# The dt chain behind the softplus goes from VectorE to GpSimd, its reciprocal to ScalarE, with a new order of the pieces

## The diff under test

VectorE keeps the first two instructions of the chain (v and |v|). The seven behind them leave it. GpSimd makes them in eight: w = 1 + u; (w - 1) and then minus u, which was one instruction; max(v, 0), which was joined with an addition; the product with the reciprocal; the sum; the difference; and `dta`. The reciprocal 1/w is no longer an instruction of VectorE but ScalarE's exp(-ln w), behind its logarithm, with a semaphore of its own. VectorE's first instruction of the next unit now waits until `dta` is made. All places in the tables are new, for every engine and the sync queue; the instructions of the other pieces are the same. The diff, cut to the chain and to the places of the pieces beside it:

```diff
...
     ln_ready = sem("ln_ready")
+    recip_ready = sem("recip_ready")
     dta_ready = sem("dta_ready")
...
         def softplus_ln(u):
             act.wait_ge(w_ready, u + 1)
             A(dt_ln[:], dt_w[:], ACT.Ln).then_inc(ln_ready, 1)
+            act.wait_ge(ln_ready, u + 1)
+            A(dt_r[:], dt_ln[:], ACT.Exp, scale=-1.0).then_inc(recip_ready, 1)
...
-             ((12.2, 28.7, 42.1, 64.8), softplus_exp),
+             ((12.2, 29.1, 42.7, 64.5), softplus_exp),
-             ((12.8, 30.1, 44.9, 67.6), softplus_ln),
+             ((12.9, 32.2, 43.4, 69.6), softplus_ln),
...
+        in_dt = Steps(dt_order)
+
+        def dt_sum(u):
+
+            pool.wait_ge(u_ready, u + 1)
+            POOL.tensor_scalar(dt_w[:], dt_u[:], 1.0, None, ALU.add).then_inc(w_ready, 1)
+            pool.wait_ge(w_ready, u + 1)
+            in_dt.add(POOL.tensor_scalar(dt_c[:], dt_w[:], -1.0, None, ALU.add))
+            in_dt.settle(pool)
+            in_dt.add(POOL.tensor_tensor(dt_c[:], dt_c[:], dt_u[:], ALU.subtract))
+            in_dt.add(POOL.tensor_scalar(dt_abs[:], dt_v[:], 0.0, None, ALU.max))
+
+        def dt_last(u):
+
+            of = u % DECAYS
+            if u:
+                bank_filled(pool, 1, "sums", u - 1)
+                bank_filled(pool, 0, "cs", u - 1)
+            pool.wait_ge(recip_ready, u + 1)
+            wait(pool, xdt_ready, G * (u - DECAYS + 1))
+            in_dt.settle(pool)
+            in_dt.add(POOL.tensor_tensor(dt_c[:], dt_c[:], dt_r[:], ALU.mult))
+            in_dt.add(POOL.tensor_tensor(dt[:, of, :], dt_abs[:], dt_ln[:], ALU.add))
+            in_dt.settle(pool)
+            in_dt.add(POOL.tensor_tensor(dt[:, of, :], dt[:, of, :], dt_c[:], ALU.subtract))
+            in_dt.settle(pool)
+            if u == 0:
+                pool.wait_ge(negA_ready, 1)
+            POOL.tensor_tensor(dta[:], dt[:, of, :].rearrange("p (b h) -> p b h", b=G).unsqueeze(2)
+                               .to_broadcast([P, G, 3, NH]), neg_A.unsqueeze(1).unsqueeze(1).to_broadcast([P, G, 3, NH]),
+                               ALU.mult).then_inc(dta_ready, 1)
...
-        run([((19.6, 40.3, 47.8, 57.4, 60.8, 66.7, 84.5, 87.9), inputs_of_tile),
-             ((39.7, 47.2, 56.8, 66.1, 75.3, 83.9, 91.3, 101.9), scale_state)])
+        run([((12.6, 29.5, 43.1, 66.9), dt_sum),
+             ((13.8, 34.0, 44.2, 70.3), dt_last),
+             ((30.6, 36.5, 48.1, 51.5, 55.9, 77.3, 83.5, 86.9), inputs_of_tile),
+             ((35.5, 47.2, 54.9, 65.9, 76.3, 82.5, 93.9, 100.5), scale_state)])
...
-        in_dt = Steps(dt_order)
-
         def dt_raw(u):
             if u == 0:
                 dve.wait_ge(row_spread, 1)
                 V.tensor_copy(of_heads_all[:], bank[:, 6, 2:2 + 2 * NH]).then_inc(row_copied, 1)
                 dve.wait_ge(row_copied, 1)
             bank_filled(dve, 1, "dt", u)
+            wait(dve, dta_ready, u)
             V.tensor_tensor(dt_v[:].rearrange("p (b h) -> p b h", b=G),
                             bank[:, 1, 0:GH].rearrange("p (b h) -> p b h", b=G),
                             repeat(dt_bias, G), ALU.add).then_inc(bank_read[1], 1)
             bank_taken(dve, 1, "dt", u)
             V.scalar_tensor_tensor(out=dt_abs[:], in0=dt_v[:], scalar=-1.0, in1=dt_v[:], op0=ALU.mult,
                                    op1=ALU.max).then_inc(v_ready, 1)
-
-        def dt_sum(u):
-
-            dve.wait_ge(u_ready, u + 1)
-            V.tensor_scalar(dt_w[:], dt_u[:], 1.0, None, ALU.add).then_inc(w_ready, 1)
-            dve.wait_ge(w_ready, u + 1)
-            in_dt.add(V.reciprocal(dt_r[:], dt_w[:]))
-            in_dt.add(V.scalar_tensor_tensor(out=dt_c[:], in0=dt_w[:], scalar=-1.0, in1=dt_u[:],
-                                             op0=ALU.add, op1=ALU.subtract))
-            in_dt.settle(dve)
-            in_dt.add(V.tensor_tensor(dt_c[:], dt_c[:], dt_r[:], ALU.mult))
-
-        def dt_last(u):
-
-            of = u % DECAYS
-            if u:
-                bank_filled(dve, 1, "sums", u - 1)
-                bank_filled(dve, 0, "cs", u - 1)
-            dve.wait_ge(ln_ready, u + 1)
-            wait(dve, xdt_ready, G * (u - DECAYS + 1))
-            in_dt.settle(dve)
-            in_dt.add(V.scalar_tensor_tensor(out=dt[:, of, :], in0=dt_v[:], scalar=0.0, in1=dt_ln[:],
-                                             op0=ALU.max, op1=ALU.add))
-            in_dt.settle(dve)
-            in_dt.add(V.tensor_tensor(dt[:, of, :], dt[:, of, :], dt_c[:], ALU.subtract))
-            in_dt.settle(dve)
-            dve.wait_ge(negA_ready, 1)
-            V.tensor_tensor(dta[:], dt[:, of, :].rearrange("p (b h) -> p b h", b=G).unsqueeze(2)
-                            .to_broadcast([P, G, 3, NH]), neg_A.unsqueeze(1).unsqueeze(1).to_broadcast([P, G, 3, NH]),
-                            ALU.mult).then_inc(dta_ready, 1)
...
-             ((12.5, 29.2, 43.7, 65.9), dt_sum),
-             ((13.7, 30.4, 46.0, 68.2), dt_last),
-             ((16.4, 36.7, 50.7, 74.4), split_sums),
+             ((17.7, 38.7, 54.5, 75.2), split_sums),
-             ((17.9, 33.5, 46.8, 69.3), tap((2, 3), 0)),
+             ((15.1, 32.4, 45.4, 65.8), tap((2, 3), 0)),
...
```

More of the change, by code:

```diff
@@ L36 @@
 UNITS = HALVES * QUADS
[L38 to L44, removed]
+FILL_AT = (100.6, 102.8, 103.1, 104.6, 105.6, 107.3, 107.6, 109.9, 110.5, 111.9, 114.4, 115.9, 116.7, 117.7,
+           118.9, 119.6, 120.2, 122.3, 122.6, 122.8, 123.9, 125.6, 127.2, 128.5)
+READ_AT = (104.1, 105.1, 106.0, 106.9, 109.1, 110.0, 110.9, 114.0, 115.4, 116.3, 117.3, 118.2, 119.1, 120.0,
+           120.9, 121.9, 122.3, 124.1, 125.7, 126.8, 127.9, 129.0, 130.2, 131.3)
+RAISE_AT = (103.0, 103.5, 104.5, 105.6, 106.4, 108.0, 109.5, 110.6, 113.9, 114.5, 116.2, 116.7, 118.0, 118.6,
+            119.5, 120.8)
+NEGATE_AT = (100.6,)
 AFTER_MAX = 3
@@ L120, in state_space_and_qkv @@
     USES_AT = (
[L121 to L132, removed]
+        {"xn": (7.8, 24.8, 39.7, 59.4),
+         "bc": (11.5, 29.6, 42.0, 60.9),
+         "cs": (15.4, 37.5, 48.1, 71.9),
+         "g": (55.5, 76.5, 93.9, 109.2),
+         "out": (57.5, 78.1, 95.4, 110.8),
+         "n2": (67.2, 84.9, 103.5, 118.4),
+         "qv": (69.3, 86.0, 105.9, 121.5)},
+        {"dt": (8.7, 27.4, 41.5, 62.4),
+         "x": (13.5, 30.6, 43.0, 66.2),
+         "sums": (17.0, 35.7, 51.0, 72.5),
+         "z": (23.2, 38.4, 56.1, 77.1),
+         "k": (70.0, 86.8, 106.7, 121.0)})
     number = [{(use, u): n for n, (_, use, u) in enumerate(sorted((at, use, u) for use, places in uses.items()
@@ L440, in load_qk @@
             sp.dma_start(keep["q"][:, :, of_q], q_pairs[:, :, of_q]).then_inc(q_loaded[v], 16)
[L442 to L446, removed]
+        run([((19.4, 40.4, 56.4, 80.2), build_segments),
+             ((31.4, 37.2, 43.3, 59.3, 61.6, 75.7, 84.3, 91.5), pad_inputs),
+             ((22.3, -34.9, -1.9, 29.4), late_loads),
+             ((71.2, 88.0, 107.8, 123.2), store_qk),
+             ((83.2, 93.9, 115.0, 128.0), load_qk)])
     def scalar(act, raised, negated):
@@ L624, in second_part @@
             nc.scalar.copy(qk_part[:, 1, :], qk_rest[:]).then_inc(part1_ready, 1)
-        run([((8.8, 25.5, 36.6, 58.6), modulate),
-             ((19.4, -7.6, 25.4, 56.7), other_rstd),
+        run([((8.8, 24.8, 39.6, 59.8), modulate),
+             ((22.0, -7.6, 25.4, 56.7), other_rstd),
              ((10.5, -19.3, 13.7, 45.0), negate_A),
-             ((13.6, 31.9, 42.8, 65.0), copy_channels(0, 'bc', slice(2, 4))),
-             ((12.2, 28.7, 42.1, 64.8), softplus_exp),
-             ((15.4, 30.5, 46.2, 67.7), copy_channels(1, 'x', slice(0, 2))),
-             ((12.8, 30.1, 44.9, 67.6), softplus_ln),
[L633 to L648, removed]
@@ new lines, in scalar @@
+             ((13.6, 30.8, 43.8, 63.1), copy_channels(0, 'bc', slice(2, 4))),
+             ((12.2, 29.1, 42.7, 64.5), softplus_exp),
+             ((15.4, 34.0, 49.1, 68.1), copy_channels(1, 'x', slice(0, 2))),
+             ((12.9, 32.2, 43.4, 69.6), softplus_ln),
+             ((18.9, 37.7, 55.4, 74.9), decay),
+             ((26.3, 40.8, 57.3, 78.3), silus),
+             ((53.5, 72.5, 92.0, 105.0), rstd_of_y),
+             ((54.1, 73.4, 92.5, 108.5), scale_y),
+             ((56.3, 77.3, 94.7, 110.1), copy_gT),
@@ new lines, in scalar @@
+             ((60.9, 81.3, 97.8, 113.4), rstd_of_x1),
+             ((64.7, 82.6, 99.4, 115.1), rms_of_h2),
+             ((65.9, 83.7, 102.2, 117.2), scale_h2),
+             ((67.0, 85.3, 104.0, 120.3), copy_n2T),
+             ((70.2, 87.3, 106.9, 122.5), first_part),
+             ((71.0, 87.0, 107.7, 123.0), copy_v),
+             ((73.0, 88.8, 111.1, 124.2), second_part),
+             ((29.8, 33.4, 45.3, 50.6, 61.8, 71.3, 81.8, 89.8), copy_rows),
+             ((27.7, 42.2, 48.6, 59.3, 62.4, 74.3, 84.5, 90.4), exponential(0)),
@@ L649, in scalar @@
+             ((28.2, 42.9, 51.3, 60.4, 72.0, 79.7, 87.8, 90.9), exponential(1)),
+             ((38.7, 45.9, 61.4, 66.7, 77.8, 89.2, 93.5, 95.4), copy_y)],
```

(46 more changed lines are left out.)

## What the kernel has to compute

```python
zxbcdt = u @ in_proj_w.T
dt = jax.nn.softplus(zxbcdt[..., -NHEADS:] + dt_bias)
A = -jnp.exp(A_log)
...
y = _ssd_chunked(x * dt[..., None], A * dt, Bh, Ch, CHUNK)   # decays: exp of sums of A * dt
...
x = x + ga * attn(h)
...
x = x + gb * ffn(h)    # attention with 16 heads of 8, then top 2 of 8 experts
```

## Where the time went without the edit

| | before |
|---|---|
| time, median of 3 | 278.11 us (277.37 to 278.29) |
| the profiled execution's own time | 280.14 us |
| span of the profiled core | 278.4 us |
| VectorE (DVE) busy | 210.1 us, 75% |
| TensorE (PE) busy | 233.7 us, 84% |
| ScalarE (ACT) busy | 172.2 us, 62% |
| GpSimd (POOL) busy | 49.5 us, 18% |
| chain that ended last | PE 49%, issue 18%, DVE 12%, POOL 9%, ACT 8% |

### Profiler output for the unedited kernel

The page is one execution under the profiler, slowest core; times in us unless marked ns, Lnnn a source line. Parts: engine busy times, 40 slices in busy tenths (PEclk is TensorE's granted clock), DMA queues, the critical chain, the costliest instruction groups (busy, mean ns, idle before and its releaser), DMA issues.

```text
span 278.4 us, 6770 instructions; the slowest of 8 cores (270.1 to 278.4 us)
## 1 busy us (share of the span) xinstructions
PE 233.7 (84%) x2576; PEld 150.8 (54%) x2576; DVE 210.1 (75%) x557; ACT 172.2 (62%) x310; POOL 49.5 (18%) x88
## 2 busy tenths in 40 slices
PE   1896988869976967975655999999999899999993
PEld 1664855747655626442312444444454449889993
DVE  2499899989897896598798578897889424468454
ACT  4436769498557733887301698798889684736210
POOL 9100423565050740200001110101010100000000
PEclk9998699995997975797755599999999999999999
DMA  5957201101014534025144800000000000000000
GB/s 111 231 145 123 69 11 26 28 19 30 2 26 97 137 102 118 4 61 139 52 108 124 376 8 0 2 2 0 2 0 2 2 1 4 0 2 0 19 2 19
DMA packets 28180, 15.34 MB, mean 55 GB/s; under 512 B 13844, under 2 KB 26772, under 8 KB 27764
## 3 DMA queue, kind: packets, MB, share of 16 engines
q1 hardware_dynamic: 28148, 14.91, 20.6%
HBM read 11.04 MB, written 3.60 MB: 53 GB/s over the span
## 4 chain that ended last, share of the span: by engine, by line
PE 49%; issue 18%; DVE 12%; POOL 9%; ACT 8%; DMA 1%; SPq 0%; DVEq 0%; POOLq 0%; ACTq 0%
PE bank L1537 10%; PE bank L1550 9%; PE bank L1520 6%; PE bank L1566 5%; POOL x_to L676 4%; PE bank L1470 4%; DVE row_max L1734 3%; DVE row_max L1738 2%; POOL x_dt L666 1%; PE bank L1463 1%; PE bank L1014 1%; POOL state L682 1%; DMA w_modT<-in_wmod 1%; POOL x_ds L671 1%; PE bank L1478 1%
## 5 line engine op out<-in xcount | busy, mean ns | idle before, releaser
L1652 ACT ACTIVATE seg_mix<-bank 128x1024 f32<-128x1024 f32 x64 | 62.6, 1025 | 24.5 <-PE bank L1520 24.1
L1738 DVE TENSOR_REDUCE row_max<-bank 128x1 f32<-128x512 f32 (+1 forms) x72 | 45.9, 683 | 7.0 <-PE bank L1470 6.5
L1537 PE MATMUL bank<-seg_mix,v 128*32 128x256 f32 x512 | 35.0, 393 | 0.0
L1470 PE MATMUL bank<-k,q 64*128 64x256 bf16 (+1 forms) x128 | 26.3, 378 | 5.8 <-DVE row_max L1734 5.5
L1520 PE MATMUL bank<-q,k 64*128 64x256 bf16 x256 | 28.7, 285 | 0.9 <-ACT seg_mix L1652 0.9
L1637 ACT ACTIVATE seg_rhs<-bank 128x512 f32<-128x512 f32 x16 | 9.6, 597 | 23.5 <-PE bank L1550 23.4
L1796 DVE TENSOR_TENSOR seg_rhs<-seg_rhs,bank 128x512 f32<-128x512 f32 x16 | 11.0, 687 | 15.1 <-ACT seg_rhs L1637 13.8
L1520 PEld LDWEIGHTS bank<-q,k 64*128 64x128 bf16 x256 | 10.9, 97 | 18.5 <-issue 7.3
L1537 PEld LDWEIGHTS bank<-seg_mix,v 128*32 128x32 f32 x512 | 13.6, 110 | 13.4 <-issue 6.4
L810 DVE SCALAR_TENSOR_TENSOR conv<-pre,conv_w,conv 128x256 f32<-128x256 f32 x48 | 20.0, 478 | 0.0
L1679 POOL CAST max_rows<-neg_max 128x8 bf16<-128x8 f32 x8 | 1.7, 218 | 94.3 <-DVE neg_max L1746 94.3
(11 more groups left out here) (211 smaller groups left out, 490.9 us busy)
## 6 DMA issues: line engine op xcount, KB each, us to landing
k<-k_stack SPq DMA_DIRECT2D x3, 512.0 KB, 4.1
x_pad<-x_dt SPq DMA_DIRECT2D x32, 32.0 KB, 1.9
q<-q_stack SPq DMA_DIRECT2D x4, 256.0 KB, 4.5
x_pad<-in_w_T SPq DMA_DIRECT2D x1, 1024.0 KB, 7.7
xc<-in_w_T SPq DMA_DIRECT2D x1, 1024.0 KB, 9.7
x_to<-in_w_T SPq DMA_DIRECT2D x1, 1024.0 KB, 13.2
seg_rhs<-in_neg_delta SPq DMA_DIRECT2D x4, 192.0 KB
k_stack<-qk_part SPq DMA_DIRECT2D x4, 192.0 KB, 2.4
```

Of the source, the lines that this page charges most:

```text
L1470: last = MM(bank[:, bank_of[entry] + beside, i * (end - begin):(i + 1) * (end - begin)], q[half_rows(odd), pair, queries(of, slice(t * P, ...
L1537: last = MM(bank[32 * h:32 * h + 32, 6, 0:COLS], v_pad[:, kt, u % QUADS * HEADS + h, :], probs[:, n % RING, slot_of(h), :], start=(kt == 0 ...
L1652: A(probs[:, n % RING, :, :].rearrange("p h s -> p (h s)"), bank[:, 2 * (n % 2):2 * (n % 2) + 2, :].rearrange("p k s -> p (k s)"), ACT.Exp ...
L1738: V.tensor_reduce(row_max[:, of, r, t * HEADS + heads.start:t * HEADS + heads.stop:heads.step], frm.rearrange("p (h s) -> p h s", h=len(he ...
```

## A guess before measuring

VectorE was taken to bound the state-space layer; of 3.6 us of relief in the second to fourth unit about 1.0 gets through, less a few tenths for the first: 277.2 us, 0.9 below before, range 274.3 to 280.2.

## Measured

The kernel now needs 2.2% more time.

The kernel after takes 283.26 us (median of 4 runs, 282.77 to 286.96) against 278.05 us before: a ratio of 1.0221, 95% interval 1.0167 to 1.0276. It is slower by about 5 us, and the time lies above the range of the prediction. In some executions a die falls into a slower state; ratios and intervals are made without these, so a ratio can differ a little from that of the medians.

What follows compares the result with a forecast made beforehand.

Steps and rivals of the forecast that it cites:

- VectorE is what the layer waits for: State-space layer, where the chain sits: VectorE limits it, busy for 19.05 of 20 us from 40 to 60 us.
- 3.6 us of relief: VectorE's relief over the second to fourth unit; a third or less, about 1.0 us, was let through to the end.
- a few tenths for the first: First unit: its longer chain, where VectorE has idle time anyway, takes back a few tenths of a us.
- The estimate of 2.2 us a unit for GpSimd: GpSimd's eight new chain instructions: 0.25 us for one of 64 columns, 0.45 for dta, about 2.2 us a unit.
- the new instructions hold up VectorE: VectorE beside GpSimd's chain: held even half of the time, its relief falls from 2.3 to about 1.2 us a unit.
- The forecast's own pair of rows: Two VectorE gate instructions: 0.86 us alone, 2.69 overlapping GpSimd's x_to, the extra 1.8 being just GpSimd's 1.79.
- The way to the other side: GpSimd's queue: chain beside x_dt, x_ds, x_to delays decays and rows of x about 1 us in two units; about 280.0 us.

## Afterwards

### Why the prediction was wrong

The prediction was 277.2 us with a range up to 280.2; the kernel takes 283.26 us. The main cause is one unit of four. In the second unit VectorE had made the dt chain while GpSimd scaled tile 0's rows (`x_dt`, `x_ds`, `x_to`); the change puts both on GpSimd, with the end of the chain behind tile 0's rows, and TensorE stands idle until `dta` is there. Runs show it from both sides, in the old order of the other pieces: with all four units of the chain on GpSimd the kernel takes 282.1 us, and with the second unit alone back on VectorE 276.5 us; with the second unit alone on GpSimd it takes 284.8 us against 278.35 us for none. In the new order the trace has the same late `dta` (38.32 us against 32.39), but there the unit wasn't moved back by itself, so its share of the 5.2 us isn't shown.

- **That VectorE is what the layer waits for, so that its relief is the gain, is the step that failed.** It rested on a busy share of 95% from 40 to 60 us. After the change VectorE is busy for 13.04 us of those 20 and the kernel is slower, so a busy VectorE was not the whole limit. A share of a stretch doesn't say which result TensorE waits for in the second unit. The profile before had it in the timeline: `dta` ended at 32.39 us and the sums of it started at 32.99; on six of the eight cores they started 0.1 us behind `dta`, and TensorE had waited 0.6 to 0.9 us for it. So `dta` had no slack worth the name, and it was to move to an engine that was busy in just that stretch.
- **For the units other than the second, the direction was right.** The prediction took 3.6 us of relief over the second, third and fourth unit and let about 1.0 us through, less a few tenths for the first. With the first, third and fourth unit on GpSimd the kernel gains 1.9 us (ratio 0.9944, 0.9916 to 0.9973); the mean span of the eight cores falls by 1.1 us. That this comes from VectorE's relief wasn't shown: in that kernel one piece of GpSimd, tile 5's inputs, stands later too.
- **The estimate of 2.2 us a unit for GpSimd was too low.** It was worked out from instructions of 256 columns, with 0.25 us for one of 64. The eight instructions take 3.6 us a unit. Beside an idle VectorE, one of 64 columns takes 0.32 to 0.37 us where VectorE's product of the same size takes 0.23, and the first instruction of the chain has a mean of 0.59 us. The Trainium skill, GPSIMD Engine Reference, section 3.1, says that an instruction passes two software dispatch hops on GpSimd against one on VectorE; the short instructions here agree in direction. Waits of 0.08 us between the chain's own steps come on top.
- **That the new instructions hold up VectorE was right in kind.** The seven instructions that left had held VectorE for 9.4 us in all, and its busy time fell by only 4.1. The taps' mean went from 478 to 589 ns, 5.7 us over 48 of them (25.7 against 20.0). With the chain alone on GpSimd it is 502 ns and with the second unit back 475 ns, so most of it comes with the new order, and none of it with the other three units. The Trainium skill, SBUF — State Buffer, section "Who interferes with whom", says that an instruction of VectorE with two inputs in SBUF contends with one of GpSimd that reads SBUF, and that the order of issue decides which one is blocked. The taps have two such inputs, and eight of them take 4.94 us beside GpSimd's work in the kernel after against 3.24 us beside an idle GpSimd before: the trace agrees that they are held up. The forecast's own pair of rows was a looser match than it seemed: the gate instructions that took 1.8 us more lay beside only 1.6 us of `x_to`, and beside the next instruction of GpSimd as well, a product of 0.86 us.
- **The way to the other side was named, and its size was off.** The prediction gave the queue behind `x_dt`, `x_ds` and `x_to` about 1 us in each of two units, 280.0 us. It is about 6 us in one unit (5.6 when that unit goes back, 5.9 to 6.5 when it goes alone) and nothing that shows in the others. Three things make it so large. The first is the queue itself: on the slowest core the chain runs from 28.47 to 32.39 us on VectorE and from 28.34 to 36.31 on GpSimd, and 3.3 of these 4.1 us more are tile 0's rows, which stand between the chain's two parts. The second is that TensorE has no other piece ahead of the sums in its static order and waits for 4.8 us. The third is that it comes back at a granted clock of 0.50, the lower of its two levels (1.2 of 2.4 GHz), so that the 14 sums take 3.22 us instead of 1.67 to 1.75 and the pieces behind them are slow too. As a mean of the eight cores with and without that unit's move, the sums start 4.1 us later and TensorE comes to tile 0's `x_to` 6.2 us later, so about two thirds of the delay stand in front of the sums and a third comes behind them. The following unit can't start before, and the layer doesn't catch up. The Trainium skill, TensorE: Matmul & The Clock Gate, "What's actually happening", has an idle array fall to 1.2 GHz; the granted clock in the stretch behind this wait agrees.
- **The prediction gave the new order no price of its own, and it has one.** The new order has VectorE make the statistics of the later tiles behind the first unit's taps, 5 us later, and TensorE waits 4.26 us for the second unit's normalised x. With that piece and the normalisation put back early, the kernel after takes 280.4 us instead of 283.3. The move alone costs 3.7 us and the move with the new order 5.2, so the rest of the new order must win back more than a microsecond of what this piece loses; that difference is worked out, not run.
- **A tempting repair was wrong in the new order and untried in the old one.** With the chain ahead of tile 0's inputs on GpSimd, the kernel took 287.65 us: `dta` came 3.9 us earlier, but `x_to` 2 us later, and in the new order TensorE asks for `x_to` first. In the old order it asks for `dta` first, then for the copy of `x_dt`, for which it already waited 0.79 us, and for `x_to` 6 us after that is made. A chain ahead of `x_ds` and `x_to` wasn't run there. So the cost of about 6 us is that of the move with the chain's end behind all of tile 0's rows, and it isn't shown that the move would cost as much at another place.

The order's own share stays open. With the chain back on VectorE at the ranks of the new order, the kernel took 290.6 us, but there the chain stands behind four taps in VectorE's queue, which neither the kernel before nor the one after has.

### What to carry to other kernels

Before work is moved to an idler engine, look in the timeline at what that engine does in the same stretch of every repetition, and at how long after its end each result is first used. A result that is used 0.1 us after it ends has no slack, and putting it behind other work delays its user by all of that work (here 3.3 us), whether that work is urgent or not. A move can be right for some repetitions and wrong for one; here three units of four on GpSimd gave 0.6%, and the remaining one, alone, cost 2%. And a busy share of 95% doesn't make an engine the limit: take the wait that ends last in front of the consumer.

### What the runs showed of the hardware

With the second unit's chain moved, TensorE stood idle for 3.6 to 4.9 us in front of the sums and came back at a granted clock of 0.50 on all eight cores, and the same 14 matmuls took about 3.2 us instead of 1.67 to 1.75. The length of the last wait alone doesn't tell the clock. With the chain on GpSimd in three units only, two cores ran the sums at half clock after an idle time of 1.7 us. In the kernel after, six cores began them at 38.42 us behind the same last wait of 0.50 us, four at a clock of about 0.50 and two at 1.00. GpSimd is held up beside VectorE too: one of its instructions of 64 columns took 0.37 us while VectorE was idle and up to 0.92 us beside it.
